# A decoder block on eight cores: the place of the gate weight load, and new orders for four engines

**Profiler page.** One profiled execution on the slowest core, in us unless ns is written; L12 is line 12 of the kernel. 1 busy time (PEld: TensorE's weight loads), 2 busy tenths in 40 slices (PEclk: granted clock), 3 DMA queues, 4 the chain that ended last, 5 costly groups with the idle time before them and its releaser, 6 DMA issues.

```text
span 180.4 us, 4015 instructions; the slowest of 8 cores (177.5 to 180.4 us)
## 1 busy us (share of the span) xinstructions
PE 165.2 (92%) x1378; PEld 134.9 (75%) x1378; DVE 134.1 (74%) x355; ACT 117.5 (65%) x301; POOL 99.5 (55%) x139
## 2 busy tenths in 40 slices
PE   7769678999999898989999999999898999999992
PEld 6658566667877766847789788878685888898891
DVE  1589846988887989898596478877879967475563
ACT  2667654976874576556677967676654467787860
POOL 4535513596099588604357466568723455465752
PEclk9999988999999999999999999999999999999998
DMA  5733953344623006000000000000000100000001
GB/s 138 201 146 91 194 198 104 87 115 110 245 50 81 25 5 241 24 4 2 4 2 0 0 0 4 2 0 4 0 0 2 58 0 4 0 0 2 0 4 60
DMA packets 8700, 9.95 MB, mean 55 GB/s; under 512 B 784, under 2 KB 8016, under 8 KB 8272
## 3 DMA queue, kind: packets, MB, share of 16 engines
q1 hardware_dynamic: 7312, 8.68, 16.8%
q10 hardware_dynamic: 1368, 1.02, 2.0%
HBM read 5.99 MB, written 0.52 MB: 36 GB/s over the span
## 4 chain that ended last, share of the span: by engine, by line
PE 63%; DVE 14%; DMA 6%; POOL 5%; ACT 5%; issue 3%; SPq 1%; ACTq 1%; POOLq 0%; DVEq 0%
PE pY L1079 12%; PE pV L974 5%; DMA stacks<-split 4%; PE pS L931 4%; PE pV L1079 3%; PE pH L1053 3%; PE pT L960 3%; PE pX L854 3%; PE pH L1055 3%; PE pH L1054 3%; PE pU L1053 3%; PE pU L1055 3%; PE pU L1054 3%; DMA xl<-x_dram 3%; DVE mx L712 2%
## 5 line engine op out<-in xcount | busy, mean ns | idle before, releaser
L505 POOL TENSOR_TENSOR xw<-qr,xw 128x512 f32<-128x512 f32 x17 | 22.0, 1292 | 16.7 <-ACT qr L628 8.8
L505 POOL TENSOR_TENSOR xw<-kr,xw 128x512 f32<-128x512 f32 x16 | 20.5, 1284 | 18.4 <-ACT kr L628 15.9
L1079 PE MATMUL pY<-w_d,xn1T 128*128 128x128 f32 x212 | 28.4, 276 | 0.8 <-ACT kr L630 0.8
L1079 PEld LDWEIGHTS pY<-w_d,xn1T 128*128 128x128 f32 x212 | 27.0, 191 | 2.8 <-issue 1.4
L712 DVE TENSOR_REDUCE mx<-pS 128x4 f32<-128x512 f32 x32 | 21.9, 685 | 8.4 <-PE pS L931 8.4
L824 DVE SCALAR_TENSOR_TENSOR th<-th,pH 128x512 f32<-128x512 f32 x27 | 18.4, 683 | 12.5 <-ACT th L605 12.2
L560 ACT ACTIVATE PT<-pT 128x512 f32<-128x512 f32 x32 | 19.1, 596 | 8.5 <-PE pT L960 8.3
L605 ACT ACTIVATE th<-pH 128x512 f32<-128x512 f32 x27 | 16.4, 609 | 10.4 <-PE pH L1055 10.4
L628 ACT ACTIVATE qr<-pY,comb 128x128 f32<-128x128 f32 x60 | 17.2, 374 | 5.9 <-PE pY L1079 5.9
L830 DVE SCALAR_TENSOR_TENSOR xn1T<-th,pU 128x512 f32<-128x512 f32 x27 | 18.5, 687 | 2.6 <-PE pY L1079 1.7
L960 PE MATMUL pT<-stacks 120*128 120x128 bf16 x128 | 15.1, 220 | 1.0 <-ACT PT L560 1.0
(11 more groups left out here) (210 smaller groups left out, 424.3 us busy)
## 6 DMA issues: line engine op xcount, KB each, us to landing
stacks<-split SPq DMA_DIRECT2D x20, 128.0 KB
gate_raw<-gate_dram SPq DMA_DIRECT2D x1, 1152.0 KB, 8.8
up_raw<-up_dram SPq DMA_DIRECT2D x1, 1152.0 KB, 7.9
w_d<-down_dram SPq DMA_DIRECT2D x1, 1152.0 KB, 5.8
xl<-x_dram SPq DMA_DIRECT2D x4, 128.0 KB, 4.8
stacks<-split ACTq DMA_DIRECT2D x4, 128.0 KB
ctxs<-ctxT_dram SPq DMA_DIRECT2D x1, 480.0 KB, 5.4
stacks<-bias_rows_dram SPq DMA_DIRECT2D x3, 128.0 KB
```

The costliest lines, as they stand in the source:

```text
L505: pool.tensor_tensor(so_far, yw[i % 2], so_far, ALU.add).then_inc(s.acc_ok, 1)
L1079: last = pe.matmul(bank[:, q * SEQ:(q + 1) * SEQ], gb[:, i % 2, q * SEQ:(q + 1) * SEQ], w_d[:, e, :], start=True, stop=True)
```

**Old kernel.**

| what | us |
|---|---|
| median of 3 runs (182.22 to 182.61) | 182.34 |
| the profiled execution's own time | 182.23 |
| its span on the slowest core (core 3) | 180.4 |
| spans of cores 0, 2, 4, 5, 6, 7 | 177.5, 177.7, 177.8, 178.8, 177.9, 178.5 |
| spans of cores 1 and 3, with granted clocks 0.991 and 0.986 | 180.4, 180.4 |
| TensorE busy on core 3 | 165.2 (92%) |
| VectorE, ScalarE, GpSimd busy | 134.1, 117.5, 99.5 |
| gate load, issue to landing | 8.8 |

**Computes.**

```python
x = x + attn(layernorm(x), wq, wk, wv, out_w, out_b)      # 16 heads of 8
x = x + xattn(layernorm(x), ctx, ctx, lens, lens, W, b)   # one head, 120 keys
x = x + ffn(layernorm(x), router_w, bias, gate_w, up_w, down_w, sh_gate_w, sh_up_w, sh_down_w)

def ffn(x, ...):
    h = einsum('td,edf->etf', x, gate_w)
    u = einsum('td,edf->etf', x, up_w)
    y = einsum('etf,efd->etd', silu(h) * u, down_w)
    return einsum('etd,te->td', y, combine) + (silu(x @ sh_gate_w) * (x @ sh_up_w)) @ sh_down_w
```

**Modification.** In the queue order of SyncE the gate load `LG.0` moves from behind `ST.5` to behind `ST.11`. The orders of TensorE, VectorE, ScalarE and GpSimd are replaced by others of the same steps; only the fillers `KW` differ in number. No other line changes. The diff, with the first rows of each table:

```diff
 TENSOR_ORDER = steps("""
-    KW.3 A1.0 KW.8 AK.0 A1.1 AQ.0 AV.0 AQ.1 A1.2 KW.7 VW.0 AV.1 AK.1 KW.3 AQ.2 AK.2 A1.3 KW.7 S.0 KW.5 S.1 KW.4 AV.2 S.2 AQ.3 S.3 S.4 M.0 VW.1 S.5
-    T.0 AK.3 T.1 V.0 S.6 KW.2 T.2 KW.1 S.7 V.1 T.3 S.8 M.1 V.2 V.3 S.9 T.4 C1.0 S.10 T.5 V.4 S.11 C2.0 T.6 S.12 V.5 C3.0 M.2 T.7 S.13 KW.1 KW.2 V.6
-    V.7 KW.2 S.14 T.8 C1.1 C4.0 S.15 T.9 C2.1 C5.0 V.8 S.16 T.10 C3.1 M.3 V.9 S.17 T.11 V.10 S.18 T.12 C4.1 V.11 C6.0 S.19 KW.1 T.13 KW.1 C5.1 S.20
-    V.12 C7.0 T.14 S.21 V.13 KW.1 KW.1 T.15 S.22 C6.1 C1.2 V.14 V.15 C7.1 S.23 C2.2 M.4 C1.3 AV.3 C3.2 C2.3 C3.3 KW.3 M.5 S.24 KW.8 T.16 S.25 KW.1
...
+    KW.2 KW.1 KW.2 KW.2 KW.2 KW.2 KW.2 A1.0 AQ.0 AK.0 A1.1 KW.2 KW.2 KW.1 KW.2 KW.1 KW.2 KW.2 AK.1 KW.2 KW.2 KW.2 KW.1 AV.0 AQ.1 VW.0 A1.2 KW.2 AV.1
+    AK.2 A1.3 AQ.2 S.0 AK.3 S.1 AV.2 KW.2 S.2 VW.1 S.3 AQ.3 S.4 KW.1 KW.2 M.0 S.5 T.0 S.6 KW.2 T.1 V.0 S.7 T.2 V.1 S.8 KW.2 KW.1 KW.1 KW.1 KW.1 M.1
+    S.9 T.3 V.2 KW.2 S.10 T.4 KW.1 S.11 V.3 KW.1 KW.2 T.5 S.12 C1.0 V.4 T.6 M.2 S.13 V.5 C2.0 T.7 S.14 C3.0 V.6 V.7 T.8 S.15 KW.1 KW.1 C1.1 T.9 S.16
+    C2.1 V.8 M.3 C4.0 C3.1 T.10 S.17 KW.1 V.9 C5.0 T.11 S.18 V.10 C4.1 T.12 S.19 V.11 KW.1 KW.1 KW.1 C6.0 C5.1 S.20 T.13 V.12 C6.1 S.21 T.14 C7.0
+    C7.1 S.22 V.13 T.15 V.14 S.23 C1.2 V.15 KW.2 C1.3 M.4 C2.2 KW.1 C2.3 C3.2 M.5 KW.2 C3.3 S.24 KW.2 KW.2 AV.3 T.16 KW.2 S.25 KW.1 KW.2 KW.1 T.17
...
 """)
 VECTOR_ORDER = steps("""
-    A0.0 A0.1 N1.0 FL.2 FL.3 N1.1 A0.2 AK.0 AQ.0 A3.0 N1.2 A4.0 A0.3 AQ.1 FL.6 N1.3 AK.1 AQ.2 AK.2 A3.1 S.0 FL.7 S.1 S.2 S.3 A4.1
-    A3.2 S.4 M.0 AQ.3 S.5 AK.3 S.6 FL.10 S.7 A4.2 S.8 M.1 S.9 FL.11 S.10 C1.0 S.11 S.12 C3.0 S.13 M.2 N2.0 S.14 C1.1 S.15 A3.3
-    C5.0 S.16 C3.1 S.17 M.3 N2.1 S.18 S.19 A4.3 C5.1 S.20 S.21 C7.0 S.22 C1.2 C7.1 S.23 C1.3 M.4 N3.0 C3.2 N3.1 C3.3 S.24 N2.2 N2.3
...
+    A0.0 FL.2 N1.0 A0.1 FL.3 FL.6 N1.1 AQ.0 AK.0 A0.2 A3.0 A0.3 AK.1 A4.0 N1.2 N1.3 FL.7 AQ.1 A3.1 FL.10 AK.2 AQ.2 S.0 A4.1 S.1 FL.11 S.2 A3.2 S.3
+    S.4 M.0 S.5 AQ.3 S.6 S.7 A4.2 S.8 S.9 M.1 S.10 S.11 AK.3 S.12 C1.0 S.13 M.2 S.14 C3.0 S.15 C1.1 A3.3 N2.0 S.16 C3.1 S.17 M.3 N2.1 S.18 C5.0 S.19
+    C5.1 S.20 A4.3 S.21 S.22 C7.0 C7.1 S.23 C1.2 C1.3 N3.0 M.4 N3.1 C3.2 C3.3 M.5 N2.2 S.24 S.25 N2.3 S.26 C5.2 C5.3 S.27 C7.2 C7.3 S.28 M.6 N3.2
...
 """)
 SCALAR_ORDER = steps("""
-    FL.0 A1.0 FL.1 A1.1 AV.0 B3.0 A3.0 B4.0 ST.0 A4.0 A1.2 ST.3 FL.4 VW.0 A3.1 AV.1 B3.1 FL.5 A3.2 ST.6 A1.3 B4.1 B3.2 A4.1 ST.9 FL.8
-    M.0 FL.9 T.0 VW.1 T.1 A4.2 B4.2 T.2 W.0 T.3 M.1 A3.3 U.0 T.4 T.5 B3.3 C2.0 T.6 W.1 T.7 M.2 U.1 T.8 C4.0 A4.3 T.9
-    C2.1 W.2 T.10 M.3 P2.0 T.11 B4.3 T.12 C4.1 C6.0 U.2 T.13 AV.2 P2.1 T.14 T.15 C6.1 U.3 M.4 C2.2 C2.3 MD.4 W.3 M.5 W.4 AV.3
-    T.16 C4.2 C4.3 T.17 P2.2 P2.3 C6.2 MD.5 C6.3 T.18 T.19 W.5 T.20 U.4 L3.0 M.6 T.21 R.0 MD.6 T.22 E.0 T.23 E.1 T.24 U.5 M.7
...
+    FL.0 A1.0 FL.1 FL.4 A3.0 A1.1 B3.0 A4.0 B4.0 AV.0 ST.0 ST.3 B3.1 A1.2 VW.0 AV.1 A3.1 A1.3 B4.1 ST.6 A4.1 B3.2 FL.5 A3.2 ST.9 FL.8
+    M.0 B4.2 T.0 A4.2 T.1 VW.1 T.2 FL.9 M.1 T.3 W.0 T.4 U.0 T.5 T.6 A3.3 M.2 C2.0 T.7 B3.3 A4.3 U.1 T.8 W.1 T.9 C2.1
+    C4.0 M.3 T.10 T.11 B4.3 C4.1 P2.0 T.12 U.2 P2.1 T.13 C6.0 C6.1 T.14 W.2 T.15 U.3 W.3 M.4 AV.2 C2.2 C2.3 MD.4 M.5 W.4 W.5
+    T.16 MD.5 T.17 C4.2 C4.3 T.18 P2.2 P2.3 C6.2 T.19 C6.3 AV.3 U.4 M.6 T.20 T.21 L3.0 T.22 T.23 E.0 MD.6 R.0 E.1 U.5 F.0 T.24
...
 """)
 POOL_ORDER = steps("""
-    MS.0 A0.0 XK.0 A0.1 A0.2 A3.0 A4.0 A0.3 A3.1 MK.0 A4.1 M.0 A3.2 MK.1 MK.2 MK.3 MK.4 M.1 MK.5 W.0 A4.2 A3.3 M.2 XB.0 XB.1 N2.0
-    M.3 N2.1 C6.0 XW.0 W.1 XW.1 W.2 C6.1 A4.3 M.4 N3.0 XB.2 N3.1 M.5 N2.2 N2.3 XW.2 XW.3 W.3 C6.2 C6.3 M.6 N3.2 N3.3 W.4 W.5
-    XB.3 M.7 MK.6 F.0 MK.7 F.1 N2.4 N2.5 XW.4 F.2 XW.5 F.3 F.4 C6.4 F.5 F.6 C6.5 N3.4 N3.5 F.7 F.8 F.9 N2.6 N2.7 F.10 XW.6
...
+    MS.0 XK.0 A0.0 A0.1 A3.0 A0.2 A4.0 A0.3 A3.1 A4.1 MK.0 MK.1 A3.2 M.0 A4.2 M.1 XB.0 W.0 M.2 XB.1 A3.3 XB.2 XB.3 A4.3 N2.0 M.3
+    N2.1 MK.2 MK.3 MK.4 C6.0 XW.0 XW.1 C6.1 W.1 W.2 M.4 N3.0 M.5 N3.1 XW.2 N2.2 N2.3 W.3 W.4 C6.2 XW.3 M.6 C6.3 N3.2 N3.3 W.5
+    M.7 F.0 F.1 N2.4 N2.5 XW.4 XW.5 F.2 F.3 MK.5 F.4 MK.6 F.5 MK.7 C6.4 C6.5 F.6 N3.4 N3.5 F.7 F.8 N2.6 N2.7 XW.6 XW.7 F.9
...
 """)
 SYNC_ORDER = steps("""
-    LX.0 LM.0 LX.1 LQ.0 LK.0 LB.0 LX.2 LX.3 LC.0 LL.0 LR.0 ST.1 ST.2 ST.4 ST.5 LG.0 ST.7 ST.8 LB.1 ST.10 ST.11 ST.12 ST.13 ST.14 ST.15 ST.16 ST.17
+    LX.0 LM.0 LX.1 LQ.0 LK.0 LB.0 LX.2 LX.3 LC.0 LL.0 LR.0 ST.1 ST.2 ST.4 ST.5 ST.7 ST.8 LB.1 ST.10 ST.11 LG.0 ST.12 ST.13 ST.14 ST.15 ST.16 ST.17
 """)
```

More of the change, by code:

```diff
@@ L82 @@
[L82 to L85, removed]
@@ L86 @@
-    E.21 F.19 E.22 F.20 E.23 E.24 F.21 F.22 E.25 F.23 E.26 E.27 F.24 F.25 E.28 F.26 E.29 F.27 F.28 E.30 E.31 F.29 F.30 E.32 F.31 E.33 E.34 F.32 F.33
-    E.35 F.34 F.35
+    KW.2 KW.1 KW.2 KW.2 KW.2 KW.2 KW.2 A1.0 AQ.0 AK.0 A1.1 KW.2 KW.2 KW.1 KW.2 KW.1 KW.2 KW.2 AK.1 KW.2 KW.2 KW.2 KW.1 AV.0 AQ.1 VW.0 A1.2 KW.2 AV.1
+    AK.2 A1.3 AQ.2 S.0 AK.3 S.1 AV.2 KW.2 S.2 VW.1 S.3 AQ.3 S.4 KW.1 KW.2 M.0 S.5 T.0 S.6 KW.2 T.1 V.0 S.7 T.2 V.1 S.8 KW.2 KW.1 KW.1 KW.1 KW.1 M.1
+    S.9 T.3 V.2 KW.2 S.10 T.4 KW.1 S.11 V.3 KW.1 KW.2 T.5 S.12 C1.0 V.4 T.6 M.2 S.13 V.5 C2.0 T.7 S.14 C3.0 V.6 V.7 T.8 S.15 KW.1 KW.1 C1.1 T.9 S.16
@@ new lines @@
+    C2.1 V.8 M.3 C4.0 C3.1 T.10 S.17 KW.1 V.9 C5.0 T.11 S.18 V.10 C4.1 T.12 S.19 V.11 KW.1 KW.1 KW.1 C6.0 C5.1 S.20 T.13 V.12 C6.1 S.21 T.14 C7.0
+    C7.1 S.22 V.13 T.15 V.14 S.23 C1.2 V.15 KW.2 C1.3 M.4 C2.2 KW.1 C2.3 C3.2 M.5 KW.2 C3.3 S.24 KW.2 KW.2 AV.3 T.16 KW.2 S.25 KW.1 KW.2 KW.1 T.17
+    V.16 S.26 C4.2 C4.3 T.18 C5.2 KW.2 C5.3 V.17 V.18 S.27 C6.2 T.19 C6.3 C7.2 KW.2 V.19 C7.3 KW.2 S.28 M.6 T.20 KW.1 KW.1 C1.4 S.29 V.20 T.21 L3.0
+    S.30 T.22 S.31 V.21 T.23 E.0 R.0 V.22 V.23 E.1 F.0 C1.5 T.24 M.7 T.25 C2.4 F.1 T.26 V.24 V.25 E.2 T.27 C2.5 C3.4 V.26 V.27 C3.5 T.28 E.3 F.2 E.4
@@ L88 @@
+    C4.4 F.3 T.29 C5.4 E.5 C4.5 F.4 E.6 C5.5 F.5 V.28 E.7 F.6 T.30 E.8 C6.4 C6.5 T.31 V.29 C7.4 E.9 F.7 V.30 V.31 C7.5 C1.6 F.8 C1.7 E.10 C2.6 C2.7
+    F.9 C3.6 C3.7 E.11 F.10 C4.6 E.12 F.11 C5.6 C4.7 E.13 C5.7 F.12 C6.6 C6.7 E.14 F.13 C7.6 C7.7 E.15 F.14 E.16 L3.1 F.15 E.17 R.1 F.16 E.18 E.19
+    E.20 F.17 F.18 E.21 E.22 F.19 F.20 E.23 F.21 F.22 E.24 F.23 E.25 E.26 F.24 F.25 E.27 F.26 E.28 E.29 F.27 E.30 F.28 F.29 E.31 E.32 F.30 E.33 F.31
+    F.32 E.34 F.33 E.35 F.34 F.35
 """)
 VECTOR_ORDER = steps("""
-    A0.0 A0.1 N1.0 FL.2 FL.3 N1.1 A0.2 AK.0 AQ.0 A3.0 N1.2 A4.0 A0.3 AQ.1 FL.6 N1.3 AK.1 AQ.2 AK.2 A3.1 S.0 FL.7 S.1 S.2 S.3 A4.1
@@ L92 @@
-    A3.2 S.4 M.0 AQ.3 S.5 AK.3 S.6 FL.10 S.7 A4.2 S.8 M.1 S.9 FL.11 S.10 C1.0 S.11 S.12 C3.0 S.13 M.2 N2.0 S.14 C1.1 S.15 A3.3
-    C5.0 S.16 C3.1 S.17 M.3 N2.1 S.18 S.19 A4.3 C5.1 S.20 S.21 C7.0 S.22 C1.2 C7.1 S.23 C1.3 M.4 N3.0 C3.2 N3.1 C3.3 S.24 N2.2 N2.3
-    M.5 S.25 C5.2 C5.3 S.26 S.27 C7.2 C7.3 S.28 N3.2 N3.3 S.29 S.30 C1.4 M.6 L3.0 S.31 K0.0 K1.0 E.0 K2.0 E.1 C1.5 M.7 K3.0 E.2
-    C3.4 E.3 N2.4 C3.5 E.4 N2.5 E.5 E.6 C5.4 C5.5 E.7 E.8 C7.4 C7.5 E.9 N3.4 N3.5 E.10 C1.6 C1.7 E.11 C3.6 C3.7 E.12 N2.6 N2.7
@@ L96 @@
-    E.13 C5.6 C5.7 E.14 C7.6 C7.7 E.15 N3.6 N3.7 E.16 L3.1 E.17 K0.1 K1.1 E.18 K2.1 E.19 E.20 K3.1 E.21 E.22 E.23 E.24 E.25 E.26 E.27
-    E.28 E.29 E.30 E.31 E.32 E.33 E.34 E.35 F.34 F.35 G.35
+    A0.0 FL.2 N1.0 A0.1 FL.3 FL.6 N1.1 AQ.0 AK.0 A0.2 A3.0 A0.3 AK.1 A4.0 N1.2 N1.3 FL.7 AQ.1 A3.1 FL.10 AK.2 AQ.2 S.0 A4.1 S.1 FL.11 S.2 A3.2 S.3
+    S.4 M.0 S.5 AQ.3 S.6 S.7 A4.2 S.8 S.9 M.1 S.10 S.11 AK.3 S.12 C1.0 S.13 M.2 S.14 C3.0 S.15 C1.1 A3.3 N2.0 S.16 C3.1 S.17 M.3 N2.1 S.18 C5.0 S.19
+    C5.1 S.20 A4.3 S.21 S.22 C7.0 C7.1 S.23 C1.2 C1.3 N3.0 M.4 N3.1 C3.2 C3.3 M.5 N2.2 S.24 S.25 N2.3 S.26 C5.2 C5.3 S.27 C7.2 C7.3 S.28 M.6 N3.2
@@ L98 @@
+    N3.3 S.29 S.30 L3.0 C1.4 S.31 E.0 K0.0 K1.0 E.1 C1.5 M.7 K2.0 K3.0 E.2 C3.4 E.3 N2.4 C3.5 E.4 N2.5 E.5 E.6 C5.4 C5.5 E.7 E.8 C7.4 E.9 N3.4 C1.6
+    C7.5 C1.7 E.10 C3.6 N3.5 C3.7 N2.6 E.11 N2.7 E.12 C5.6 C5.7 E.13 E.14 C7.6 C7.7 N3.6 E.15 N3.7 E.16 L3.1 E.17 K0.1 K1.1 E.18 K2.1 E.19 E.20 K3.1
+    E.21 E.22 E.23 E.24 E.25 E.26 E.27 E.28 E.29 E.30 E.31 E.32 E.33 E.34 E.35 F.34 F.35 G.35
 """)
 SCALAR_ORDER = steps("""
-    FL.0 A1.0 FL.1 A1.1 AV.0 B3.0 A3.0 B4.0 ST.0 A4.0 A1.2 ST.3 FL.4 VW.0 A3.1 AV.1 B3.1 FL.5 A3.2 ST.6 A1.3 B4.1 B3.2 A4.1 ST.9 FL.8
@@ L102 @@
-    M.0 FL.9 T.0 VW.1 T.1 A4.2 B4.2 T.2 W.0 T.3 M.1 A3.3 U.0 T.4 T.5 B3.3 C2.0 T.6 W.1 T.7 M.2 U.1 T.8 C4.0 A4.3 T.9
-    C2.1 W.2 T.10 M.3 P2.0 T.11 B4.3 T.12 C4.1 C6.0 U.2 T.13 AV.2 P2.1 T.14 T.15 C6.1 U.3 M.4 C2.2 C2.3 MD.4 W.3 M.5 W.4 AV.3
-    T.16 C4.2 C4.3 T.17 P2.2 P2.3 C6.2 MD.5 C6.3 T.18 T.19 W.5 T.20 U.4 L3.0 M.6 T.21 R.0 MD.6 T.22 E.0 T.23 E.1 T.24 U.5 M.7
-    F.0 C2.4 T.25 E.2 MD.7 T.26 C2.5 T.27 F.1 E.3 T.28 F.2 E.4 U.6 F.3 E.5 C4.4 T.29 F.4 E.6 C4.5 F.5 E.7 P2.4 P2.5 T.30
-    F.6 E.8 C6.4 C6.5 F.7 T.31 E.9 F.8 E.10 U.7 F.9 E.11 C2.6 C2.7 F.10 E.12 F.11 E.13 C4.6 C4.7 F.12 E.14 P2.6 P2.7 C6.6 C6.7
@@ L107 @@
-    F.13 E.15 F.14 E.16 L3.1 F.15 E.17 R.1 E.18 F.16 E.19 E.20 F.17 F.18 E.21 E.22 F.19 F.20 E.23 E.24 F.21 F.22 E.25 E.26 F.23 F.24
```

(17 more changed lines are left out.)

**Predicted.** The prediction took the kernel, where the change acts, as bound by the first quarter's stacking, with TensorE waiting. It summed 182.34 - 1.5 (landing) - 1.0 (shorter gap) + 0.5 (missing fillers) = 180.3 us, range 178.6 to 182.2 us.

**Outcome.** Change in run time: +1.0%.

| | before | after |
|---|---|---|
| median time, us | 182.22 (180.64 to 182.61, 7 runs) | 184.02 (182.89 to 184.26, 7 runs) |
| ratio after to before | | 1.0104, 95% interval 1.0061 to 1.0146 |
| profiled execution: its own time, us | 182.23 | 182.90 |
| its span on the slowest core, us | 180.4 | 181.1 |
| cores with a clock below 0.993 in it | 2 of 8 | 6 of 8 |

A forecast was written before the change was run, and what follows sets the result against it.

The forecast's parts named there:

- landing 1.5 us earlier without it: At the first quarter's stacking transfers: moving the gate load behind the second quarter's transfers makes them land about 1.5 us earlier.
- a loss in the mask filling: Ahead of the ScalarE splits: more mask filling stands there, taking back part of a possible 0.5 us gain.
- a gain in VectorE's order: First quarter's query rotated ahead of the third quarter's statistics: may give another 0.5 us.
- The shorter gap: TensorE's gap before the first score: shortening it gives back perhaps 1 us on the slowest, lowest-clock core.
- missing fillers: Right before the first score: filler matmuls are gone, so a gap may cost the clock again; charged 0.5 us.
- 1.5 of 2 us reach the end: From first score to kernel end: 1.5 of 2 us gained is carried, as TensorE, 92% busy, absorbs little.
- The other side: Gate conversion ahead of the exponentials: ScalarE stalls 2 to 3 us, clock still falls, ending at 183.2 us; slower: 0.16.

**Why the prediction was wrong.**

The forecast was 180.3 us, faster; the kernel took 184.02 us, slower. The main cause of the measured loss is TensorE's granted clock, at a place for which the forecast had no term. The new TensorE order dropped seven filler matmuls (work whose result nobody reads) ahead of the transposes of the third norm, TensorE then sat idle there for 1.19 us and shortly behind it for another 0.56 us, and five of the eight cores in the profile fell from full to half clock (2.4 to 1.2 GHz) at 72.4 to 74.4 us, for 3.4 us each. Over all executions, a core that fell once ended 1.6 us later than one that did not (mean span 180.14 against 178.51 us), and one that fell twice, or for twice as long, 3.5 us later (182.03 us). In the executions compared, cores had fallen in 36 of 216 cases before, none of them for long; after, in 37 of 56, seven of them for long. As the slowest of eight cores is the time, the typical slowest core went from one fall to a long one, 180.1 to 182.2 us of span at the median. Put back alone, the seven fillers took the ratio to the old kernel from 1.0104 (1.0061 to 1.0146) to 1.0044 (0.9999 to 1.0089), and the cores fell in 9 of 64 cases, about as often as in the old kernel. With ten more fillers ahead of the first score step no core fell in 80 cases and the ratio was 0.9970 (0.9938 to 1.0003), or 181.54 us, not told apart from the old kernel. Taken out of the old kernel alone, the same seven made it 1.1 us slower (183.17 against 182.03 us). The Trainium skill, "TensorE: Matmul & The Clock Gate", section "HAM oscillation — how this bites in real kernels", describes a kernel in which TensorE waits about 3 to 5 us for a transfer between stretches of matmuls, and the array's clock drops again at each of these waits. The traces here agree that a wait between matmuls can cost the clock, at 24 us behind a wait of 2.37 us for the transfers (core 7) and at 72 to 74 us behind the waits for the norm; but 1.19 and 0.56 us are much shorter than the waits there, and the measurement decides.

Point by point:

- *The gate load's traffic delays the first quarter's transfers; landing 1.5 us earlier without it.* The size was right for the load alone: moved alone in the old kernel, it brought the landing from 23.0 to 21.5 us (mean of the cores). The Trainium skill, "DMA: Bandwidth & Descriptors", section "Queues, rings and completion order", says that each DMA engine takes turns among the queues that have work for it. The runs agree with that in the new orders: with the load put back into the changed kernel with the seven and the ten fillers, the landing went from 23.3 to 26.2 us, and the last to land there was a transfer on ScalarE's queue, 11.17 us under way on core 4, while the load is on SyncE's. In the old kernel the last to land stood on the load's own queue, ahead of it, so turns among queues are not what delayed it; what did is open.
- *So in the changed kernel the last of the six transfers lands 1.5 us earlier, and the first score with it.* This step failed first. The last transfer landed at 23.1 us against 23.0, and the first score ended at 23.5 us before and at 23.6 after (means). The new orders spent the gain ahead of the transfers. Two of the six go out on ScalarE's queue behind the copy of the first values, and TensorE's new order puts the matmuls of that copy behind other work and seven fillers, so the copy ended at 16.1 us instead of 12.4, and the two transfers went out at 15.7 and 17.0 us instead of 13.5 and 15.1 (means); the second of them ends the chain on seven of the eight cores. The split parts themselves were ready at about the old time (12.8 against 13.4 us). I had looked for a loss in the mask filling and for a gain in VectorE's order; the term was missing because I had not followed TensorE's and ScalarE's orders to the issue of these transfers. That the late issue takes the whole 1.5 us is read from traces and not tested: the second quarter's transfers, which now go out from 20.3 us on, may take a part.
- *The shorter gap gives back perhaps 1 us of clock, less 0.5 us for missing fillers.* The sign was wrong. The gap ahead of the first score had not closed (1.70 and 2.20 us on cores 0 and 3, 2.0 us in the mean against 1.2 before). I looked for missing fillers at that one wait. The row of fillers ahead of the third norm's transposes stood in the full tables of TensorE's order, as `KW.7 L3.0` before and as a bare `L3.0` after, and I gave it no term.
- *1.5 of 2 us reach the end.* Also wrong: the early steps did gain something, and the late orders took it back. On core 2, which never fell, the lead was 1.2 us at the ninth score step, 0.1 us at the 25th, and the core ended 0.4 us late. Over all cores that never fell the mean spans are 178.51 against 178.26 us, so only about 0.25 us of the loss is there at full clock. Which step of the late orders takes the lead back is open; new orders up to the 17th score step with the old ones behind them took 184.77 us, with 3.04 us of mask building by GpSimd on the chain, and do not answer it.
- *The other side: ScalarE stalls 2 to 3 us for the gate weights.* It did not happen. The load was issued at 27.29 us instead of the 30 us that I had taken from the old row, since the new orders send the second quarter's last transfers earlier, and the conversion came at 38.16 us with no wait. With the old orders the same move does stall ScalarE, by 4.43 us, and the kernel took 185.31 us. So in this pair of kernels the move needed the new orders.

**What to carry to other kernels.**

When an order of steps is rewritten around a transfer, look for every filler that stood ahead of a wait and check that the wait still has one; here an open wait of 1.19 us, with one of 0.56 us behind it, made most cores fall, and a core that fell once ended 1.6 us later in the mean. With eight cores the time is a maximum, so count how many cores fall and how often, over all executions, before reading any difference between two traces of one slow core. And read a gain at a landing only after following each engine's order up to the issue of that transfer.

**What the runs showed of the hardware.**

Short waits were enough for the clock to fall. In the changed kernel TensorE on core 4 was idle for 1.19 us, then worked, was idle for 0.56 us, and its clock fell at 74.1 us; with seven fillers back the first wait was 0.34 us on it, the second still 0.56 us, and no core of that profile fell there. The same waits do not make all cores fall: cores 2 and 6 kept their clock. The falls in the profiles lasted 3.4 us, some 6.8 us and, once, 10.2 us (core 4 of the changed kernel with the seven and the ten fillers and the gate load back in its old place, where TensorE did nothing from 24 to 28 us). And a load of 1,152 KB on SyncE's queue, issued right behind four transfers of 128 KB with two more on ScalarE's queue, delayed the last of the six by 1.5 us in the old orders and 2.9 us in the new ones.
